# One program for the edge stream and the attention softmax in a graph network kernel, with 16-bit counts and a one-product slot rank

### Which function is being tuned?

```python
x = x * rsqrt(mean(x*x) + EPS) * rms_w @ W_down             # 1250 x 256
xl, xr = (x @ Wl).reshape(n, H, D), (x @ Wr).reshape(n, H, D)   # 4 heads of 64
msg = xl[src] + xr[dst]                                     # one row per edge, and one self loop per node
e = einsum('ehd,hd->eh', where(msg > 0, msg, 0.2 * msg), att)
alpha = softmax of e over the edges of one dst
out = segment_sum(alpha[..., None] * xl[src], dst) @ W_up
# then: layernorm(x + out); two SAGE layers (mean over dst);
# a sparse linear layer whose weights are scattered by (dst, src); two GCN layers with deg ** -0.5
```

### What does the change do?

Three things are done.

1. The score and the softmax phase become one program, `stream_phase`. A small sum at its start finds, for every dst tile, how many windows POOL must have passed; POOL counts windows up in `progress`, and SyncE loads a tile's scores when its count is reached. The softmax buffers lie over those of the stream, two units ahead instead of four.
2. The counts stay in SBUF as 16-bit integers and are used there by the softmax; the copy in HBM is 16-bit too. The degrees are no longer taken behind the stream but in the chain, at the stage `a1`, by a VectorE sum and one small product per tile. The test of whether a count is large moves into `prepare_phase`. The last multiply of a softmax unit moves from GpSimd to VectorE.
3. In `prepare_phase` the two base rows of an edge's slot are loaded into rows 125 and 126 of the one-hot matrix, and the matrix of the rank gets ones there, so that one product makes rank plus base.

```diff
@@ prepare_phase, SyncE
-                if q >= 2:
-                    eng.wait_ge(ranked, (q - 1) * PC // COLS)
-                eng.dma_start(base_in[:, q % 2, :, 0:COLS * NB], base_tab[...]).then_inc(base_landed[q % 2], 16)
+                eng.dma_start(hot[EP:EP + 2, q * PB:(q + 1) * PB, 0:COLS * NB], base_tab[...]).then_inc(base_landed[q], 16)
@@ prepare_phase, TensorE
-                eng.matmul(here, within[:, :], hot[:, n, 0:COLS * NB], start=True, stop=False)
-                eng.matmul(here, ones_2[:, :], base_in[:, q % 2, n % PB, 0:COLS * NB], start=False, stop=True)\
-                   .then_inc(ranked, 1)
+                eng.matmul(here, within[:, :], hot[:, n, 0:COLS * NB], start=True, stop=True).then_inc(ranked, 1)
@@ stream_phase, SyncE, behind the loads of the stream
+            eng.dma_start(lin_b[:, :, :], lin_tab...partition_broadcast(P)).then_inc(lin_in, 16)
+            (four loads into left)
             eng.wait_ge(flushed, 1)
+            for t in range(2):
+                eng.dma_start(adj_tab[t * P:(t + 1) * P, :], adj[:, t, :]).then_inc(adj_first, 16)
             for t in range(NT):
+                if t == 2:
+                    (stores of wt, then of adj[2:])
+                    eng.wait_ge(wt_out, 16 * (D // P))
+                if t >= 4:
+                    eng.wait_ge(topped, half((q - 2) * HEADS + HEADS - 1, d) + 1)
+                passed = eng.value_load(need[0:1, t:t + 1], min_val=1, max_val=WINDOWS + 1)
+                eng.wait_ge(progress, passed)
+                eng.dma_start(scores[:, t % 4, :], s_tab[t * P * NPAD:(t + 1) * P * NPAD, :]...)
@@ stream_phase, POOL, in the loop of the scatters
+                if i >= HEAD + 2 and (i - HEAD - 2) % WIN == 0:
+                    eng.sem_inc(progress, 1)
                 eng.indirect_dma_start(s_tab, bass.IndirectOffsetOnAxis(ap=pair_i[:, c:c + 1], axis=0),
                                        score[:, c * HEADS:(c + 1) * HEADS], None).then_inc(scattered[i % 3], 16)
@@ stream_phase, VectorE, behind the stream
-            (degrees, their maximum, reciprocal and root)
+            for n in range(LEAD):                              # LEAD = 2
+                tops(n)
+            for t in range(2):
+                loops(t)
+            eng.wait_ge(wt_out, 16 * (D // P))
             for n in range(UNITS):
                 parts(n)
-                if n + HEADS < UNITS:
-                    tops(n + HEADS)
+                if n + LEAD < UNITS:
+                    tops(n + LEAD)
                 if n >= 2 and n % 2 == 0:
                     invert(n // 2 - 1)
@@ chain_phase, VectorE, stage a1
+                    eng.tensor_reduce(by_src[:, i % 2, :], here.rearrange("p (s c) -> p c s", s=NT), AX.X, ALU.add)
@@ chain_phase, TensorE, in the middle of job a1
+                eng.matmul(turn[:, 0:1], by_src[:, i % 2, :], ones[:, 0:1], start=True, stop=True).then_inc(turned, 1)
```

More of the change, by code:

```diff
@@ L10 @@
 I32 = mybir.dt.int32
+U16 = mybir.dt.uint16
 ALU = mybir.AluOpType
@@ L157, in prepare_phase @@
         base_out = sem("pr_base_out")
-        base_landed = [sem(f"pr_base_landed{k}") for k in range(2)]
+        base_landed = [sem(f"pr_base_landed{k}") for k in range(PIECES)]
         within_ready = sem("pr_within_ready")
@@ L266, in _ @@
             eng.affine_select(out=before[:, :], in_=ones[:, :], compare_op=ALU.is_gt, fill=0.0, base=0,
-                              pattern=[[1, P]], channel_multiplier=-1).then_inc(masks, 1)
+                              pattern=[[1, P]], channel_multiplier=-1).then_inc(filled, 1)
+            eng.wait_ge(filled, 3)
+            eng.affine_select(out=before[:, :], in_=before[:, :], compare_op=ALU.is_ge, fill=1.0, base=EP - 1,
+                              pattern=[[0, P]], channel_multiplier=-1).then_inc(masks, 1)
             blocks = ones[0:NB, 0:NB].rearrange("p (a b) -> p a b", a=NT)
@@ L555, in _ @@
                .then_inc(chunks_ready, 1)
+            eng.wait_ge(sizes_turned, 1)
+            step(eng.tensor_reduce(most_f[:, :], pdt[0:1, HID:HID + NB], AX.X, ALU.max))
+            step(eng.tensor_scalar(most_f[:, :], most_f[:, :], COUNT_EXACT / P, None, ALU.is_gt))
+            step(eng.tensor_copy(wide[:, :], most_f[:, :]))
             eng.wait_ge(consts_in, 80)
@@ L623, in _, with stream_phase @@
             eng.wait_ge(summed_up, 1)
-def score_phase(nc, sem, edge_tab, xlr_tab, att, chunk_tab, row_tab, s_tab, adj_tab, wt_tab,
-                deg_inv, deg_rsqrt, wide, routed, cell_row):
+def stream_phase(nc, sem, edge_tab, xlr_tab, att, chunk_tab, row_tab, s_tab, adj_tab, wt_tab, lin_tab, ot_tab, carry):
+    PAIRS = NT // 2
+    UNITS = PAIRS * HEADS
+    W2 = 2 * P
+    LEAD = 2
     U = 6
@@ L642, in score_phase, with both, so @@
     Q = NC // CH
+    WINDOWS = (NC - HEAD) // WIN
+    routed, cell_row = carry[:, 0:3, :], carry[:, 3, :]
     with ExitStack() as ctx:
+        stream = ExitStack()
+        def both(name, shape, dt=F32):
+            return ctx.enter_context(nc.sbuf_tensor("st_" + name, shape, dt))
         def sb(name, shape, dt):
-            return ctx.enter_context(nc.sbuf_tensor("sc_" + name, shape, dt))
+            return stream.enter_context(nc.sbuf_tensor("sc_" + name, shape, dt))
         def ps(name, shape):
-            return ctx.enter_context(nc.psum_tensor("sc_" + name, shape, F32))
+            return stream.enter_context(nc.psum_tensor("sc_" + name, shape, F32))
+        def so(name, shape, dt=F32):
+            return ctx.enter_context(nc.sbuf_tensor("so_" + name, shape, dt))
+        score = carry[:, :, :].rearrange("p k n -> p (k n)")
+        pair_i = both("pair_i", [P, NC], I32)
+        need = both("need", [1, 16], I32)
+        need_f = both("need_f", [1, NT])
+        groups_f = both("groups_f", [1, NT])
+        adj = both("adj", [P, NT, NPAD], U16)
+        lin_b = both("lin_b", [P, HEADS, NPAD])
+        left = both("left", [P, NT, 2, 3 * HD])
+        ident = both("ident", [P, P])
         local = sb("local", [P, 2, NC], F32)
         weight = sb("weight", [P, NC], F32)
-        pair_i = sb("pair_i", [P, NC], I32)
         pair_f = sb("pair_f", [P, NC], F32)
@@ L675, in score_phase @@
         cell = sb("cell", [1, 2], F32)
[L676 to L680, removed]
+        tile_f = sb("tile_f", [1, NG], F32)
+        tile_i = sb("tile_i", [1, NT], F32)
+        ends = sb("ends", [1, WINDOWS], F32)
+        passes = sb("passes", [1, NT, NG], F32)
+        wt = sb("wt", [P, NT, D], F32)
         acc = ps("acc", [P, 2 * NPAD])
@@ L685, in score_phase @@
         records = wt[:, :, :].rearrange("p t n -> p (t n)")[:, 0:NC * 4].rearrange("p (c w) -> p c w", w=4)
-        landed = adj[:, 0:4, :].rearrange("p a n -> p (a n)").rearrange("p (t n) -> p t n", t=NT)
+        landed = wt[:, 2:7, :].rearrange("p a n -> p (a n)").rearrange("p (t n) -> p t n", t=NT)
+        stream.close()
+        prob = so("prob", [P, 2, LEAD, NPAD])
+        top = so("top", [P, NT, HEADS])
+        low = so("low", [P, NT, HEADS])
+        rest = so("rest", [P, 2, W2])
+        value = so("value", [P, 2, W2])
+        out_t = so("out_t", [P, 2, 2, W2])
+        part = so("part", [P, 2, NT, W2])
+        scores = so("scores", [P, 4, NPAD * HEADS])
+        turn = ctx.enter_context(nc.psum_tensor("so_turn", [P, 2, 3 * 512], F32))
+        summed_in = ctx.enter_context(nc.psum_tensor("so_acc", [P, 2, 512], F32))
         tabs_in = sem("sc_tabs_in")
@@ L713, in score_phase, with half @@
         flushed = sem("sc_flushed")
[L714 to L719, removed]
+        chunk_in = sem("sc_chunk_in")
+        need_consts = sem("sc_need_consts")
+        need_ready = sem("sc_need_ready")
+        lin_in = sem("sc_lin_in")
+        left_in = sem("sc_left_in")
+        left_ones = sem("sc_left_ones")
+        progress = sem("sc_progress")
+        wt_out = sem("sc_wt_out")
+        adj_first = sem("sc_adj_first")
+        adj_rest = sem("sc_adj_rest")
+        scores_in = [sem(f"so_scores_in{k}") for k in range(4)]
+        loops_added = sem("so_loops_added")
+        topped = sem("so_topped")
+        low_ready = sem("so_low_ready")
+        prob_ready = sem("so_prob_ready")
+        turned = sem("so_turned")
+        parted = sem("so_parted")
+        summed = sem("so_summed")
+        rest_ready = sem("so_rest_ready")
+        rest_turned = sem("so_rest_turned")
+        out_done = sem("so_out_done")
+        left_out = [sem(f"so_left_out{k}") for k in range(2)]
+        def half(n, d):
+            return 2 * n + d
         block = ctx.enter_context(nc.Block())
@@ L739, in _ @@
                                   .partition_broadcast(P)).then_inc(rows_in[r], 16)
+            eng.dma_start(lin_b[:, :, :], lin_tab.rearrange("h n -> (h n)").partition_broadcast(P)).then_inc(lin_in, 16)
+            heads = xlr_tab.rearrange("(t p) (k n) -> p t k n", p=P, k=2)[:, :, 0, :]\
+                           .rearrange("p t (r two d) -> p t r two d", r=2, two=2)
+            for r in range(2):
```

(184 more changed lines are left out.)

209 lines of the change are left out of this document (29 added, 180 removed).

### Where does the old version spend its time?

How to read it: one execution, slowest core, us unless ns; L and a number is a source line. 1 busy time by engine, 2 the same in 40 slices (tenths; PEclk the granted TensorE clock), 3 DMA queues, 4 the chain that set the end, 5 groups by cost and what they waited for, 6 DMA issues and landing times.

```text
span 2645.2 us, 35103 instructions
## 1 busy us (share of the span) xinstructions
PE 2179.0 (82%) x11134; PEld 1790.0 (68%) x11139; DVE 1610.7 (61%) x2575; ACT 611.6 (23%) x1238; POOL 789.3 (30%) x761
## 2 busy tenths in 40 slices
PE   5989958888888830067769999999979999996988
PEld 4167747777777730067658888888868878785876
DVE  7699979999999600288655323432247662354257
ACT  0055542222222100133221112210022111224421
POOL 1588824777788667200010000000000000000000
PEclk9999979999999855588879999999989999998999
DMA  1344422222222310544065335632266654431246
GB/s 49 99 131 152 135 92 61 57 60 58 59 55 61 126 60 2 234 167 165 9 227 192 135 138 202 223 138 84 95 218 229 234 206 162 166 124 56 88 179 213
DMA packets 122390, 339.99 MB, mean 129 GB/s; under 512 B 34404, under 2 KB 42303, under 8 KB 120867
## 3 DMA queue, kind: packets, MB, share of 16 engines
q1 hardware_dynamic: 87395, 282.98, 30.8%
q0 software_dynamic: 33440, 52.83, 6.7%
q10 hardware_dynamic: 1440, 2.62, 0.3%
HBM read 231.96 MB, written 106.22 MB: 128 GB/s over the span
## 4 chain that ended last, share of the span: by engine, by line
PE 40%; DMA 3%; DVE 3%; issue 3%; ACT 1%; SPq 0%; POOL 0%; DVEq 0%; POOLq 0%; ACTq 0%
PE ch_acc L1701 15%; PE ch_acc L1704 15%; PE ch_acc L1703 8%; PE ch_turn L1650 2%; DMA ch_right_in<-s 1%; DMA ch_right_in<-in_L_gnn_W_self_dram 0%; DMA ch_left_in<-x 0%; DVE ch_right_lo_a L1751 0%; PE ch_turn L1658 0%; ACT ch_right_hi_a L1571 0%; DMA s<-ch_y 0%; DMA ch_right_in<-in_L_gnn_W_up_dram 0%; DMA ch_right_in<-z 0%; ACT ch_left_hi L1601 0%; DVE ch_right_lo_b L1751 0%
## 5 line engine op out<-in xcount | busy, mean ns | idle before, releaser
L1701 PE MATMUL ch_acc<-ch_right_hi_a,ch_left_hi 128*128 128x512 f32 x1520 | 604.6, 398 | 26.5 <-issue 23.3
L1704 PE MATMUL ch_acc<-ch_right_lo_a,ch_left_hi 128*128 128x512 f32 x1520 | 599.1, 394 | 0.0
L789 POOL DMA_INDIRECT s_tab<-sc_score,sc_pair_i x444 | 501.6, 1130 | 189.8 <-issue 132.8
L1701 PEld LDWEIGHTS ch_acc<-ch_right_hi_a,ch_left_hi 128*128 128x128 f32 x1520 | 289.4, 190 | 89.0 <-issue 29.5
L1704 PEld LDWEIGHTS ch_acc<-ch_right_lo_a,ch_left_hi 128*128 128x128 f32 x1520 | 289.1, 190 | 62.1
L1703 PE MATMUL ch_acc<-ch_right_hi_a,ch_left_lo 128*128 128x512 f32 x820 | 321.0, 392 | 0.0
L861 PE MATMUL sc_msgs<-sc_xlr_hi,sc_hot_t 128*128 x888 | 231.2, 298 | 62.7 <-issue 31.7
L1164 PE MATMUL so_turn<-so_ident,so_prob 128*128 128x128 f32 x400 | 65.4, 336 | 217.0 <-ACT so_prob L1131 162.8
L298 POOL DMA_INDIRECT edge_tab<-pr_record,pr_slot_i x160 | 202.8, 1267 | 126.7 <-issue 126.7
L809 ACT ACTIVATE sc_hot_w<-sc_hot,sc_weight 128x128 f32<-128x128 f32 x444 | 142.1, 390 | 374.0 <-DVE sc_hot L955 374.0
L861 PEld LDWEIGHTS sc_msgs<-sc_xlr_hi,sc_hot_t 128*128 128x128 f32 x888 | 168.9, 190 | 81.3 <-issue 81.3
(11 more groups left out here) (282 smaller groups left out, 3577.9 us busy)
## 6 DMA issues: line engine op xcount, KB each, us to landing
sc_rows<-row_tab SPq DMA_DIRECT2D x111, 256.0 KB, 3.3
s_tab<-pr_empty SPq DMA_DIRECT2D x10, 2560.0 KB
so_scores<-s_tab SPq DMA_DIRECT2D x10, 2560.0 KB, 11.0
ch_left_in<-adj_tab SPq DMA_DIRECT2D x40, 640.0 KB, 5.1
x<-ch_y SPq DMA_DIRECT2D x30, 512.0 KB, 3.0
ch_left_in<-x SPq DMA_DIRECT2D x30, 512.0 KB, 4.3
ch_row_in<-x SPq DMA_DIRECT2D x30, 512.0 KB, 5.6
z<-ch_y SPq DMA_DIRECT2D x20, 512.0 KB, 2.6
```

The lines of the kernel that those rows point to most:

```text
L789: eng.indirect_dma_start(s_tab, bass.IndirectOffsetOnAxis(ap=pair_i[:, c:c + 1], axis=0), score[:, c * HEADS:(c + 1) * HEADS], None).then_ ...
L1701: eng.matmul(here, high, right_hi(n)[:, n0:n0 + 512], start=(k == 0), stop=False, skip_group_check=True)
L1704: mm = eng.matmul(here, high, right_lo(n)[:, n0:n0 + 512], start=False, stop=(k == kt - 1), skip_group_check=True)
```

### How long did it take before?

| what | us |
|---|---|
| median of 3 runs (lowest to highest) | 2624.2 (2622.78 to 2647.72) |
| the profiled execution, and its span | 2646.95, 2645.2 |
| TensorE products busy in the span | 2179.0 |
| VectorE busy | 1610.7 |
| ScalarE busy | 611.6 |
| GpSimd busy | 789.3 |
| VectorE busy from 150 to 350 (prepare) | 199.06 |
| VectorE busy from 500 to 900 (stream) | 393.93 |
| VectorE busy from 980 to 1100 | 0.00 |
| VectorE busy from 1160 to 1280 (softmax) | 103.03 |
| TensorE busy from 1400 to 1600 (chain) | 200.00 |

### Faster or slower?

Run time went down by 5.4%.

The changed kernel takes 2479.6 us (2476.09 to 2501.98), against 2623.5 us before (2622.68 to 2647.72): a ratio of 0.946, 95% interval 0.942 to 0.950, or 144 us less. It lies within the forecast range and 36 us above its likeliest value.

The account below looks back on a forecast made before the run. The prediction took VectorE to set the softmax's pace, with POOL's scatters not binding, and TensorE to bound the chain. It summed 2624 - 165 (softmax overlap) - 20 (prepare) + 5 (chain and stream start) = 2444 us, range 2412 to 2485.

Parts of the forecast that it names:

- Where the stream's end stood, and what followed it: End of stream: VectorE free soon after 900 us, about 130 POOL scatters left, softmax idle until about 1105; change starts it at about 918.
- The softmax's own time: Softmax: about 215 us, some 10 us a unit, set by VectorE; with the change it ends near 1155 instead of 1320.
- allowances: Softmax additions: 6 us weights' store wait, 6 queued tile loads, 5 multiply moved to VectorE, 5 slower VectorE work beside POOL.
- POOL need not bind ... the last tile's scores come some 30 scatters before the end: Drain beside softmax: 130 scatters at 65 in 100 us take 200 us, ending near 1100; last tile's scores come earlier.
- The sum: Whole kernel: 2624 less 165 for the earlier softmax end, less 20 for prepare, plus 5, makes 2444 us.
- Prepare: 64 slot steps in prepare: one product of 0.6 us, the reduction sets the pace, about 20 us go.
- The chain and the start of the stream: Added costs: degree sums and small products in the TensorE-bound chain 3 us at most, new count at stream start about 2 us.
- The way to the other side: Drain and softmax: POOL and VectorE each take 1.8 times as long, softmax ends near 1305, kernel at about 2630 us.

### Why the forecast held in direction and range, and came out 36 us low

The main cause of the gain is the overlap: the softmax of the first nine dst tiles runs on VectorE, TensorE and ScalarE while POOL is still scattering. With every load of scores held back until the last scatter, and all else of the change in place, the kernel takes 2605.6 us and not 2479.6. In that variant's trace 126 scatters were left when the stream ended, against 103 in the changed kernel's; at 1.26 us each the 23 more make 29 us, which the overlap would hide only in part. So at least about 97 of the 126 us are the overlap. Another 20 to 22 us of the gain are the one-product rank in prepare.

Point by point:

- **Where the stream's end stood, and what followed it: right.** I read that VectorE was free soon after 900 us, that POOL then had about 130 scatters left, and that the softmax waited for them. The changed kernel's first maximum starts at 896.5 us; with the 22 us that prepare gave, that is the 918 us I had forecast.
- **The softmax's own time: right, with allowances that were not needed.** I took the old length and added 22 us for stores, queued loads, a multiply moved to VectorE and slower VectorE work. From the first maximum to the chain's first instruction, without the hole, it takes 253.0 - 27.8 = 225.2 us after 224.4. My sum had 242, from 918 to 1155 and the 5 us more up to that instruction. VectorE's operations are no slower beside POOL (2.48 us a maximum after 2.52); POOL is the one that is held up.
- **"POOL need not bind ... the last tile's scores come some 30 scatters before the end": this step failed.** I knew that the scatter order has empty chunks behind the last edges and took them to belong to no tile. The group table gives them to the last one, so its load waited until POOL's final count, and VectorE stood 27.8 us at 1063 us. With that count capped to the window that holds the last edges, the hole shrank to 12.3 us in an execution with a late POOL, and the lowest time fell from 2476.1 to 2446.2 us. POOL's own end came where I had put it, 1080 us, or 1102 on the old time line, where I had 1100, but that was luck: I had 130 scatters at 65 in 100 us, and in this execution 103 were left and went at 53 in 100 us. In the execution with the capped count 126 were left, and POOL ended at 1125.7 us.
- **The sum mixed two executions: this step was mis-sized.** I subtracted stage lengths of a profiled execution of 2647 us from a median of 2624. The kernel before with only the one-product rank, whose stream and softmax are those of before, shows 397.6 us from the stream's end to the chain in an execution with POOL at its faster pace, where the trace I read showed 418.2. So by these two traces some 21 us of the drain that I counted as gain came from the slower pace. The median execution was not traced; its 2624 us, 23 below the traced one, fit the faster pace.
- **Prepare: right.** 20 us forecast; alone in the kernel before, the one product lowers the shortest time by 21.7 us (2602.3 after 2624.0; the medians, over executions of both lengths, by 8.1), the stream's setup starts 23.9 us earlier, and VectorE's wait in the 64 steps falls from 24.7 to 3.6 us.
- **The chain and the start of the stream: 5 us forecast.** The chain takes 4.7 us more in the changed kernel's trace (1324.9 after 1320.1), and the stream's start with its new count is 1.5 us later than with the product alone.
- **The way to the other side**, POOL and VectorE each 1.8 times as long, happened only in part, and only for POOL: its scatters go from 0.96 to 1.31 us, and with its waits for landings the drain takes 1.89 us a scatter beside the softmax and 1.25 without it, 1.5 times as long. VectorE's maxima go from 2.52 to 2.48.

Together: 28 for the hole and 21 for the drain, less 17 of allowance not used, are 32 of the 36 us; the rest is the 3.5 us between the profiled execution and the median of the changed kernel, and what is smaller cancels to within 1 us. That the time fell in the range owes something to luck: the allowances that were not needed made up for more than half of the hole.

The Trainium skill, SBUF — State Buffer, section "Who interferes with whom", says that "a DVE instruction with two SBUF inputs contends with a GpSimd instruction that reads SBUF". The trace agrees, on POOL's side. In the order of time, two maxima (two inputs in SBUF), two multiplies by the counts (one input in PSUM, in one row) and the scatters beside them:

```profile
1053.19 2.49 DVE L1172 CUSTOM_DVE_ANT_0 so_prob<-so_scores,st_lin_b 128x1280 f32<-128x1280 f32 x1
1053.40 3.06 POOL L886 DMA_INDIRECT s_tab<-carry,st_pair_i  x1 [0.30 <-issue]
...
1055.58 2.52 DVE L1172 CUSTOM_DVE_ANT_0 so_prob<-so_scores,st_lin_b 128x1280 f32<-128x1280 f32 x1
...
1056.76 2.12 POOL L886 DMA_INDIRECT s_tab<-carry,st_pair_i  x1 [0.30 <-issue]
...
1058.25 2.89 DVE L1196 TENSOR_TENSOR so_part<-so_turn,st_adj 128x1280 f32<-128x1280 f32 x2
1059.19 0.96 POOL L886 DMA_INDIRECT s_tab<-carry,st_pair_i  x1 [0.30 <-issue]
```

The two scatters that begin beside a maximum end 0.78 us after it (1056.46 after 1055.68, 1058.88 after 1058.10), and take 3.06 and 2.12 us; the one beside the multiplies takes 0.96 us, as it does with VectorE idle.

### What carries over to other kernels?

When a consumer is let in piece by piece behind a producer, ask for every piece what exactly its count includes: here the padding at the end of the order was put down to the last piece, and the last piece set the end. Take stage lengths and the total from the same execution, and look whether the profiled one lies at the median; here 23 us stood between the two. A queue that drains behind its stage is worth overlapping when the engines of the next stage are idle, and the cost of the overlap has to be looked for on both sides; here it showed on the queue's engine and not on the consumer's.

### What was not expected of the hardware?

- A scatter is held by a VectorE maximum and runs free beside a VectorE multiply with an input in PSUM: 3.06 and 2.12 us against 0.96 us in the lines above. In the drain of the changed kernel, 8 to 12 scatters pass in 20 us of softmax, and 16 in the 20 us from 1060, most of which is the hole.
- POOL's pace in the stream has two levels in the same code in the five traces: 34 to 35 or 44 scatters in 60 us, in a stretch of about 120 us, with VectorE busy for over 59 of 60 us in all of them. At the faster one three scatters go in most of VectorE's 4.25 us rounds and one of the three is stretched; at the slower one mostly two go, and both are stretched. First the kernel before, then the one with only the one-product rank:

```profile
770.05 2.09 POOL L789 DMA_INDIRECT s_tab<-sc_score,sc_pair_i  x1 [0.30 <-issue]
772.44 1.55 POOL L789 DMA_INDIRECT s_tab<-sc_score,sc_pair_i  x1 [0.30 <-issue]
774.30 2.08 POOL L789 DMA_INDIRECT s_tab<-sc_score,sc_pair_i  x1 [0.30 <-issue]
```

```profile
718.97 1.43 POOL L784 DMA_INDIRECT s_tab<-sc_score,sc_pair_i  x1 [0.31 <-issue]
720.70 0.96 POOL L784 DMA_INDIRECT s_tab<-sc_score,sc_pair_i  x1 [0.30 <-issue]
721.97 0.96 POOL L784 DMA_INDIRECT s_tab<-sc_score,sc_pair_i  x1 [0.30 <-issue]
723.23 1.42 POOL L784 DMA_INDIRECT s_tab<-sc_score,sc_pair_i  x1 [0.30 <-issue]
```

  So the two levels differ in how the scatters fall into VectorE's round. What puts an execution on one or the other was not tried and stays open. Between these two traces it makes the drain 20.8 us longer; the times of one kernel spread by 26 to 30 us in three of the five, and which of the untraced executions are of which pace is not shown.
